# Soft-MoE vision block on one core: where the combine softmax is normalized, and who adds up the experts' sums

## The edit

The combine weights `cws` are made from `tE` instead of `gexp`, so they lack the division by the token's total; `ru`, the reciprocal of that total, multiplies `Y` in the final add. `gates` becomes `totals` and moves to the last group; the transposes of `uE` (`sum_transposes`) and `output_bias` go there too, and the first combine opens the sum in `Y`. GpSimd's `sums_rest` and its buffers are gone: VectorE adds up the next group's sums in each group (`sums_of`). GpSimd splits the w2 of expert 1 ahead of the first group. The combine weights of the first group are transposed in its first half, as in the other groups. TensorE gets five matmuls whose result nobody reads (`keep_busy`) ahead of expert 0, and its group 1 stands outside the loop. On VectorE the first slot part comes before other stages, and on ScalarE one `expert_max`. The hunks left out declare buffers and semaphores.

```diff
--- before.py
+++ after.py
@@ -31,6 +31,7 @@
 L2_EPS2 = 1e-24
 WARM_UP = 10
 PIECES = 6
+FILL = 5
 SB = S // 2
 D1 = D + 1
 DC1 = DC + 1
...
@@ -177,10 +175,12 @@
             if not isinstance(value, int) or value > 0:
                 eng.wait_ge(s, value)
 
-        def groups(eng, body):
+        def groups(eng, body, apart=1):
 
             body(0, True, False)
-            with eng.Fori(1, NG - 1) as j:
+            for j in range(1, apart):
+                body(j, False, False)
+            with eng.Fori(apart, NG - 1) as j:
                 body(j, False, False)
             body(NG - 1, False, True)
 
@@ -270,7 +270,7 @@
 
             groups(sp, body)
             for n, t in enumerate((slice(0, 2), slice(2, 3), slice(3, 4))):
-                sp.wait_ge(fin_up, n + 1)
+                sp.wait_ge(fin_up, t.stop)
                 sp.dma_start(out_v[:, t, :], xn[:, t, :]).then_inc(out_done, 16)
             sp.wait_ge(out_done, 48)
 
@@ -327,51 +327,25 @@
                                                 ALU.subtract)
                 x.then_inc(w2_lo, 1)
 
-            halvings = [0]
-
-            def sums_rest(t):
-
-                wait(pool, rest_sum, t)
-                x = pe_exp[:, t, 2 * GC:].rearrange("p (e s) -> p e s", s=S)
-                width = S
-                while width > 1:
-                    width //= 2
-                    to = tree[:, :, 0:width] if width > 1 else sE[:, t, 2 * EG:E].unsqueeze(2)
-                    y = nc.gpsimd.tensor_tensor(to, x[:, :, 0:width], x[:, :, width:2 * width], ALU.add)
-                    x = tree
-                    if width > 1:
-                        halvings[0] += 1
-                        y.then_inc(tree_up, 1)
-                        pool.wait_ge(tree_up, halvings[0])
-                y.then_inc(rest_sum, 1)
-
             def first_dwn(t):
 
                 pool.wait_ge(rE_up, t + 1)
                 weights(dwn, 0, t, rE).then_inc(dwn_up, 1)
 
-            turns((w1_first, (19.7, 34.9,)), (w2_first, (38.1,)), (pow1, (12.8, 15.1, 17.9, 23.1,)),
+            turns((w1_first, (19.7, 34.9,)), (w2_first, (38.1, 42.0,)), (pow1, (12.8, 15.1, 17.9, 23.1,)),
                   (phi_pow, (18.1,)), (pow2, (25.8, 33.5, 37.5, 40.8,)), (first_dwn, (41.4, 46.3, 46.8, 50.0,)))
+            pool.wait_ge(tE_up, NT)
 
             def body(j, first, last):
-                if first:
-
-                    pool.wait_ge(rE1_up, 1)
-                    pool.wait_ge(sl_mm, 4)
-                    for t in range(NT):
-                        weights(dwn, 1, t, rE).then_inc(dwn_up, 1)
-                    w2_first(1)
-                    for t in range(NT):
-                        sums_rest(t)
-                    pool.wait_ge(gate_up, 1)
 
                 wait(pool, cwT_mm, j)
                 for t in range(NT):
-                    x = weights(cws, j, t, gexp)
+                    x = weights(cws, j, t, tE)
                 x.then_inc(cws_up, 1)
-                if not (first or last):
+                if not last:
 
                     pool.wait_ge(sl_mm, j * 4 + 4)
+                    pool.wait_ge(sinv_up, j + 1)
                     for t in range(NT):
                         weights(dwn, j + 1, t, rE).then_inc(dwn_up, 1)
 
@@ -529,7 +503,7 @@
                   (pT, (23.1, 29.7, 33.3, 37.8,)), (xnT, (30.7, 38.4, 40.2, 43.1,)),
                   (spread, (29.5, 34.8, 38.8, 42.3,)), (near_exp, (38.1, 44.6, 45.8, 48.5,)),
                   (far_copy, (39.1, 39.7, 42.5, 45.2, 46.4, 47.1, 50.5, 52.5,)), (far_exps, (43.5, 49.6, 53.6, 56.1,)),
-                  (expert_max, (44.9, 53.0, 53.3, 57.0,)), (slots_hi_first, (51.2, 54.5,)), (gelu_table, (57.4,)),
+                  (expert_max, (44.9, 53.0, 53.3, 55.9,)), (slots_hi_first, (51.2, 54.5,)), (gelu_table, (57.4,)),
                   (lambda e: w1_split(e, e, e, 0), (18.3, 33.6,)), (lambda e: w2_split(e, e, e, 0), (36.7, 41.0,)))
 
             def body(j, first, last):
@@ -556,15 +530,14 @@
                     low_copy(0, 1)
                     if u == 1 and not last:
                         slots_hi(j + 1)
-                    if first and u == 1:
+                    if last and u == 0:
                         act.wait_ge(gT_mm, 1)
-                        nc.scalar.activation(gateT[:, :], Y[0:E, 0, :], ACT.Copy).then_inc(gT_up, 1)
-                    if u == (1 if first else 0):
+                        nc.scalar.activation(gateT[:, :], R[0:E, 4, :], ACT.Copy).then_inc(gT_up, 1)
+                    if u == 0:
                         act.wait_ge(cwT_mm, j + 1)
                         if not last:
                             wait(act, comb, j)
-                        nc.scalar.activation(cwT_last if last else cwT[:, :], Y[:, 1, :] if first else R[:, G, :],
-                                             ACT.Copy).then_inc(cwT_up, 1)
+                        nc.scalar.activation(cwT_last if last else cwT[:, :], R[:, G, :], ACT.Copy).then_inc(cwT_up, 1)
                     if more:
                         w2_split(a + 2, 0, nxt, grp)
                     low_copy(1, 0)
@@ -720,12 +693,13 @@
                 dve.wait_ge(lge_up, t + 1)
                 sum_of(t, 0, EG).then_inc(rE_up, 1)
 
-            def sums_next(_):
-
-                dve.wait_ge(far_exp, NT)
-                link(nc.vector.tensor_reduce(sE[:, :, EG:2 * EG],
-                                             pe_exp[:, :, GC:2 * GC].rearrange("p t (e s) -> p t e s", s=S), AX.X, ALU.add))
-                nc.vector.reciprocal(rE[:, :, EG:2 * EG], sE[:, :, EG:2 * EG]).then_inc(rE1_up, 1)
+            def sums_of(j):
+
+                nc.vector.tensor_reduce(sE[:, :, bass.ds(j * EG, EG)],
+                                        pe_exp[:, :, bass.ds(j * GC, GC)].rearrange("p t (e s) -> p t e s", s=S), AX.X,
+                                        ALU.add).then_inc(sum_up, 1)
+                dve.wait_ge(sum_up, j)
+                nc.vector.reciprocal(rE[:, :, bass.ds(j * EG, EG)], sE[:, :, bass.ds(j * EG, EG)]).then_inc(sinv_up, 1)
 
             def fold_qk(_):
 
@@ -755,17 +729,12 @@
                 nc.vector.tensor_tensor(xABl[:, t, :], R[:, t, 2 * P:4 * P], xABh[:, t, :].bitcast(F32),
                                         ALU.subtract).then_inc(xnT_up, 1)
 
-            def gates(_):
+            def totals():
 
                 dve.wait_ge(tE_up, NT)
-                dve.wait_ge(rest_sum, NT)
-                link(nc.vector.reciprocal(rE[:, :, 2 * EG:], sE[:, :, 2 * EG:]))
                 link(nc.vector.tensor_tensor(uE[:, :, :], sE[:, :, :], tE[:, :, :], ALU.mult))
                 link(nc.vector.tensor_reduce(uS[:, :], uE[:, :, :], AX.X, ALU.add))
-                link(nc.vector.reciprocal(ru[:, :], uS[:, :]))
-                rub = ru[:, :].unsqueeze(2).broadcast_to([P, NT, E])
-                nc.vector.tensor_tensor(gate[:, :, :], uE[:, :, :], rub, ALU.mult)
-                nc.vector.tensor_tensor(gexp[:, :, :], tE[:, :, :], rub, ALU.mult).then_inc(gate_up, 1)
+                nc.vector.reciprocal(ru[:, :], uS[:, :]).then_inc(gate_up, 1)
 
             turns((fold_qk, (7.8,)), (phi_sums, (17.8,)), (phi_lo, (29.1, 34.6,)),
                   (stats1, (11.6, 13.9, 16.7, 21.7,)), (norm1, (13.5, 15.9, 23.1, 23.8,)),
@@ -774,7 +743,8 @@
                   (xnT_lo, (31.2, 39.1, 43.2, 44.4,)), (less_near_max, (37.4, 43.8, 45.1, 47.8,)),
                   (sums, (38.6, 45.7, 46.3, 49.4,)), (far_max, (40.7, 46.7, 49.9, 53.6,)),
                   (less_far_max, (42.2, 48.4, 51.4, 54.9,)), (token_max, (43.7, 51.1, 51.2, 54.7,)),
-                  (slots_lo_first, (52.7, 56.0,)), (sums_next, (57.6,)))
+                  (slots_lo_first, (51.0, 56.0,)))
+            dve.wait_ge(far_exp, NT)
 
             def body(j, first, last):
                 for u in range(2):
@@ -794,9 +764,9 @@
                                                 ALU.add).then_inc(eo_add, 1)
 
                     h_split(a, 0)
-                    if first and u == 1:
-                        gates(0)
                     h_split(a + 1, 1)
+                    if u == 0 and last:
+                        totals()
                     if first and u == 0:
                         dve.wait_ge(w1_lo, 2)
                         dve.wait_ge(w2_lo, 2)
@@ -814,16 +784,19 @@
                     add_low(1, 1)
                     if more:
                         w2_split(a + 3, 1, nxt + 1, grp)
+                    if u == 0 and not last:
+                        sums_of(j + 1)
 
             groups(dve, body)
 
-            dve.wait_ge(half_comb, 1)
-            nc.vector.tensor_tensor(xn[:, 0:2, :], Y[:, 0, 0:2 * D].rearrange("p (a d) -> p a d", a=2), h[:, 0:2, :],
-                                    ALU.add).then_inc(fin_up, 1)
-            dve.wait_ge(comb, NG)
-            for t in range(2, NT):
-                nc.vector.tensor_tensor(xn[:, t, :], Y[:, 1, D * (t - 2):D * (t - 1)], h[:, t, :],
```

(61 more changed lines are left out.)

## What the kernel has to compute

```python
    logits = jnp.einsum('bld,des->bles', xn, phin)
    d_w = jax.nn.softmax(logits, axis=-1)
    c_w = jax.nn.softmax(logits.reshape(b, l, E * S), axis=-1)
    slots = jnp.einsum('bld,bles->besd', xn, d_w)
    h = jax.nn.gelu(jnp.einsum('besd,edh->besh', slots, w1) + b1[:, None, :], approximate=False)
    eo = jnp.einsum('besh,ehd->besd', h, w2) + b2[:, None, :]
    eo = eo.reshape(b, E * S, d)
    return jnp.einsum('bkd,blk->bld', eo, c_w)      # added to the residual h
```

## Baseline

| | |
|---|---|
| median of 3 runs | 321.73 us (321.47 to 322.56) |
| profiled execution's own time | 322.36 us |
| its span in the profile | 320.6 us |
| TensorE (PE) busy | 303.5 us (95%) |
| VectorE (DVE) busy | 244.9 us (76%) |
| ScalarE (ACT) busy | 227.3 us (71%) |
| GpSimd (POOL) busy | 68.2 us (21%) |

### One profiled run, no edit

How to read it: one execution, slowest core, us unless ns; L and a number is a source line. 1 busy time by engine, 2 the same in 40 slices (tenths; PEclk the granted TensorE clock), 3 DMA queues, 4 the chain that set the end, 5 groups by cost and what they waited for, 6 DMA issues and landing times.

```text
span 320.6 us, 7609 instructions
## 1 busy us (share of the span) xinstructions
PE 303.5 (95%) x2596; PEld 283.4 (88%) x2596; DVE 244.9 (76%) x422; ACT 227.3 (71%) x496; POOL 68.2 (21%) x127
## 2 busy tenths in 40 slices
PE   8989987989499999999999999999999999999995
PEld 8878667878399999899999999999999999999993
DVE  1347898984976779777977797789868886989751
ACT  1488769939528687868786968596959695969640
POOL 1171910998530201020102010201020102000000
PEclk9999997999779999999999999999999999999999
DMA  6991000037073374737464656565455646563112
GB/s 208 386 413 44 1 2 0 3 94 252 0 211 136 109 239 118 229 107 237 138 206 139 206 158 187 163 181 183 161 184 160 195 149 198 146 206 142 49 27 74
DMA packets 20430, 48.41 MB, mean 151 GB/s; under 512 B 2397, under 2 KB 11261, under 8 KB 20414
## 3 DMA queue, kind: packets, MB, share of 16 engines
q1 hardware_dynamic: 20414, 48.21, 47.1%
HBM read 41.51 MB, written 0.39 MB: 131 GB/s over the span
## 4 chain that ended last, share of the span: by engine, by line
PE 66%; POOL 12%; DVE 7%; DMA 5%; issue 4%; ACT 3%; SPq 1%; DVEq 0%; ACTq 0%; POOLq 0%
PE R L1061 21%; PE R L1004 18%; PE R L1062 9%; PE R L1020 9%; POOL tree L340 4%; PE Y L1076 3%; PE R L962 3%; DMA pe_exp<-xT_dram 3%; POOL w2s L326 3%; POOL w1l L318 2%; DMA eog<-eot 2%; DVE pe_exp L705 1%; PE R L1094 1%; DMA phT<-eot 1%; POOL sE L340 1%
## 5 line engine op out<-in xcount | busy, mean ns | idle before, releaser
L1061 PE MATMUL R<-w2s,hh 128*128 128x384 f32 x384 | 115.8, 368 | 3.0 <-issue 1.2
L1062 PE MATMUL R<-w2s,hl 128*128 128x192 f32 x384 | 96.9, 252 | 0.0
L433 ACT ACTIVATE hf<-R,raw 128x256 f32<-128x256 f32 x192 | 74.0, 504 | 27.4 <-PE R L1020 27.4
L1061 PEld LDWEIGHTS R<-w2s,hh 128*128 128x128 f32 x384 | 73.2, 191 | 7.3 <-issue 3.4
L1062 PEld LDWEIGHTS R<-w2s,hl 128*128 128x128 f32 x384 | 74.4, 194 | 0.0
L610 DVE TENSOR_TENSOR hl<-hf,hh 128x512 fp32r<-128x512 f32 x96 | 66.6, 721 | 2.6
L1004 PE MATMUL R<-xABh,w1h 128*128 128x256 f32 x192 | 57.1, 298 | 1.7 <-DVE xABl L634 1.7
L1004 PE MATMUL R<-xABl,w1h 128*128 128x256 f32 x192 | 54.9, 286 | 0.0
L1004 PE MATMUL R<-xABh,w1l 128*128 128x256 f32 x192 | 54.8, 285 | 0.0
L597 DVE TENSOR_TENSOR w2s<-raw,w2s 128x1152 fp32r<-128x1152 f32 x30 | 42.0, 1398 | 10.2 <-ACT w2s L420 9.9
L607 DVE CAST hh<-hf 128x512 fp32r<-128x512 f32 x64 | 28.5, 445 | 25.5 <-ACT hf L433 25.5
(11 more groups left out here) (188 smaller groups left out, 448.6 us busy)
## 6 DMA issues: line engine op xcount, KB each, us to landing
raw<-wts_dram SPq DMA_DIRECT2D x32, 579.0 KB, 6.0
raw<-wts_dram SPq DMA_DIRECT2D x32, 576.0 KB, 4.2
eog<-eot SPq DMA_DIRECT2D x56, 96.0 KB, 3.1
pe_exp<-xT_dram SPq DMA_DIRECT2D x4, 384.0 KB, 8.4
phT<-phi_dram SPq DMA_DIRECT2D x1, 768.0 KB, 9.2
phT<-eot SPq DMA_DIRECT2D x8, 96.0 KB, 2.8
eog<-wtokT_dram SPq DMA_DIRECT2D x1, 576.0 KB, 4.8
wat<-wattnA_dram SPq DMA_DIRECT2D x1, 385.5 KB
```

Of the source, the lines that this page charges most:

```text
L433: g = nc.scalar.activation(hf[:, at:at + ROWS], f1_bank_of(slot // 2, par, k)[:, m * ROWS:(m + 1) * ROWS], ACT.Gelu, bias=raw[:, slot, W1 ...
L1061: mm(bank[:, 0:2 * D], hh[:, par, t, rows], w2s[:, par, t, :], start=(t == 0), stop=False)
L1062: x = mm(bank[:, 0:D], hl[:, par, t, rows], w2s[:, par, t, 0:D], start=False, stop=(t == HT - 1))
```

## Timing with the edit

New time over old: 0.9887, so faster.

The changed kernel takes 318.57 us (median of 6 runs, 318.13 to 319.86), the kernel before 322.71 us in the same series (6 runs, 321.47 to 323.75). The ratio is 0.9887, with a 95% interval of 0.9858 to 0.9916: faster by 1.1%, which is about 4 us where 9.5 us were forecast.

What follows compares the result with a forecast made beforehand. The prediction took TensorE to bound the kernel, busy throughout a steady half group. Its terms, -10.15 - 1.0 + 0.3 + 0.8 + 0.6, summed to -9.5 us, giving 312.2 us, between 310.0 and 315.0.

Steps and rivals of the forecast that it cites:

- The part that held: Group 0's second half: without sum tree, gates and bias it runs like a steady half, 25.96 - 15.81 = 10.15 us less.
- The end: After the last group: the bias fills a DMA wait, 0.8 us more; transposes of the sums and split final add, 0.6.
- the forecast's term: Before expert 0: splitting expert 1's second weights on GpSimd before the slots may delay the logits by 0.3 us.
- The step that failed: Sums per group, 0.67 us and a reciprocal on VectorE, fall where it idles 1.18 us before the next cast: nothing charged.
- The strongest way to slower: Seven groups: sums and what they push back hold TensorE up 1.8 us each, 12.6 in all, 324.8 us; slower 0.03.
- The first half of group 0: Fillers and GpSimd no longer beside VectorE gain up to 3.3 us; weight transposes and later Gelus offset; 1.0 us net gain.

## Looking back

### Why the prediction was right about the stretch and wrong about the time

**Main cause.** The change won 9.45 us in the second half of the first group of experts and gave back 4.79 us in groups 1 to 6, because GpSimd's weights came to run beside VectorE's splits of the Gelu output (the casts and subtractions that part it into high and low). The result is 318.57 us against 322.71 us, where 312.2 us (310 to 315) had been forecast.

**The part that held.** The forecast said that TensorE stood in the first group behind GpSimd's sum tree, the gates and the bias, and that without them the second half of that group would run at the pace of half a later, steady group, 15.81 us, and so 10.15 us shorter. It ran 9.45 us shorter, in 16.44 us. Of the 9.45 us, 3.93 are idle time of TensorE and 5.52 its busy time: the bias's 1.56 us are gone, and the clock, which had fallen to 0.50 there (from 86 to 90 us), stayed at 1.00. The end was forecast 1.4 us longer, for the bias (1.56 us of matmuls into a DMA wait of 0.79 us), the transposes and the split final add. It is 1.39 us longer; the DMA wait is gone, and the transposes take 0.60 us. Expert 0 starts 0.86 us later, forecast 0.3: in the chain of waits the tokens' load lands 0.71 us later (14.43 instead of 13.72 us), which leaves 0.15 us for the change. The load itself varies: with the sums made a group earlier it lands at 14.89 us and expert 0 starts at 51.91, with the reduction left out at 13.75 and 50.71 us, which leaves 0.23 and 0.17 us. So the forecast's term was about right, and the rest is the load.

**The step that failed** is the one that charged nothing for the sums in each group, since they fall where VectorE idles 1.18 us before the next cast. As far as VectorE's own time goes it was right: with the sums in place 0.21 us of idle is left and the first cast is not late. What it left out is who waits for the sums. GpSimd needs their reciprocals before it makes the next dispatch weights. Before the change it was released by TensorE, once the slots were made or the combine weights transposed, and worked beside the subtractions of the slots and, for the combine weights, in part beside the splits of the expert weights in the other half. Now it is released by VectorE, just as the splits of the Gelu output begin, and does both sets of weights there. They slow each other: a cast takes 0.62 to 0.68 us instead of 0.42, GpSimd's dispatch and combine weights 5.39 us instead of 3.45, and the splits of a second half 6.76 us instead of 5.89. VectorE has hardly any idle time from there to the low parts of the next slots, so TensorE pays: a group takes 32.31 us instead of 31.55. The term put at nothing cost 4.79 us.

**What shows it.** With the sums made one group earlier, at the same place of the half, GpSimd is back where it was, the splits take 5.90 us, a group 31.55 us, and TensorE's waits and its longer busy time in groups 1 to 6 are gone (189.45 us busy of 189.52). That kernel takes 313.83 us, inside the forecast range, with all the sums still on VectorE. The kernel before, given nothing but a later start of GpSimd's weights, has splits of 6.76 us, groups of 32.30 us and takes 327.56 us, 4.5 us more than the 323.10 us measured beside it. With the reduction left out the kernel takes 315.14 us, which alone could be read as the price of the sums; but there GpSimd starts 0.8 us ahead of the first cast, and the splits are 0.49 us and the group 0.48 us shorter, so it too follows the overlap.

**The strongest way to slower** was to be that the sums and what they push back hold TensorE up by 1.8 us in each group. Groups did get longer, by 0.80 us on average (4.79 / 6), but not by the sums' own time.

**The first half of group 0** was forecast 1.0 us shorter, with the fillers (the five matmuls ahead of expert 0) holding TensorE's clock and a GpSimd that no longer runs beside VectorE as the reasons; it is 1.49 us shorter. TensorE's idle time there did not change (1.70 us before, 1.69 after). Its busy time fell from 16.21 to 14.73 us, with the clock at 1.00 instead of 0.91. But the clock stayed at 1.00 without the fillers too, and the half took 16.35 us there instead of 16.42. So the sign and rough size came out, but the gain is not shown to be the fillers'; why the clock held stays open.

**Why the two slow each other.** The Trainium skill, page "SBUF — State Buffer", section "Who interferes with whom", says that GpSimd's SBUF ports are shared with VectorE, that a VectorE instruction in a two-port mode (which a cast can enter) contends with GpSimd, and one with two inputs in SBUF with GpSimd instructions that read SBUF, while one with at most one SBUF input outside those modes does not. The traces agree. The casts (0.42 to 0.62 us and more) and the subtractions from two SBUF tensors (0.69 to 0.77 us) stretch beside GpSimd; which mode the casts run in is not shown. The subtractions of the slots, which have one input in PSUM, do not: with the sums made earlier GpSimd's four dispatch weights take 1.57 us beside them, and two of these subtractions take 1.28 us, as they do without GpSimd. The same section of the Trainium skill also says that the loser is blocked for the whole of the other's instruction. In the profile's durations it does not look so: the splits (5.90 us alone) and the weights (3.37 us away from the splits) would take about 9 us in turns, and both were done in 6.76. How much of a recorded duration holds the ports no run here shows.

### What to carry to other kernels

Idle time on an engine shows that work fits there, not that it is free: ask which engine waits for that work, when it will start then, and what it will run beside. In this kernel GpSimd is best released beside VectorE instructions that read PSUM, and a value that it waits for can be made one step ahead: the sums cost VectorE the same 0.93 us a group, and the kernel took 313.83 us instead of 318.57. Read an experiment by its parts as well as by its time, since taking work away also moves what that work releases.

### What the runs showed of the hardware

One GpSimd product of 128x128 takes 0.40 us beside slot subtractions, and in the changed kernel, where most run beside the splits, 0.84 us (median of the combine weights). Overlapping with the splits took GpSimd 5.39 us instead of 3.37 for the eight products of a group, and VectorE 0.87 us more. TensorE's granted clock fell to 0.62 and 0.52 after a gap ahead of expert 0 (1.75 us of idle) in the profile of the kernel before, and stayed at 1.00 after a similar gap (1.57 us of idle) in the kernel without fillers; these runs don't show what makes the difference.
